# Feed-forward tiles of 128 token rows in place of 256, with two buffers for rows and for outputs

**Profiler page.** The page is one execution under the profiler, slowest core; times in us unless marked ns, Lnnn a source line. Parts: engine busy times, 40 slices in busy tenths (PEclk is TensorE's granted clock), DMA queues, the critical chain, the costliest instruction groups (busy, mean ns, idle before and its releaser), DMA issues.

```text
span 916.0 us, 21411 instructions
## 1 busy us (share of the span) xinstructions
PE 827.0 (90%) x6846; PEld 708.8 (77%) x6847; DVE 466.7 (51%) x1062; ACT 453.9 (50%) x808; POOL 188.2 (21%) x274
## 2 busy tenths in 40 slices
PE   7698579777858989999999999999999999999976
PEld 5476467556537978888888888888888888899855
DVE  4588455544445698753343343343333333335765
ACT  2388445454426545445555555545545555555433
POOL 1000111111120000021211111112211111106775
PEclk9889765566559999999999999999999999999998
DMA  9043322223111100011111111111111111214654
GB/s 336 15 149 126 98 70 82 91 68 104 58 40 48 47 25 25 13 39 50 51 47 46 46 46 46 46 46 54 52 49 51 46 46 46 46 47 136 179 163 144
DMA packets 40734, 66.70 MB, mean 73 GB/s; under 512 B 4742, under 2 KB 30199, under 8 KB 40183
## 3 DMA queue, kind: packets, MB, share of 16 engines
q1 hardware_dynamic: 32999, 44.69, 14.4%
q0 software_dynamic: 7696, 21.51, 9.0%
HBM read 47.57 MB, written 18.61 MB: 72 GB/s over the span
## 4 chain that ended last, share of the span: by engine, by line
PE 62%; issue 16%; DVE 9%; POOL 5%; DMA 4%; ACT 3%; POOLq 0%; ACTq 0%; SPq 0%; DVEq 0%
PE bank L739 26%; PE bank L754 26%; POOL stage L478 3%; DMA stage<-expert_rows,slot_u 3%; PE bank L723 2%; PE bank L633 2%; DVE work L1265 1%; DMA stage<-in_L_ffn_experts_w_dram 1%; DVE xres L1476 1%; ACT work L863 1%; PE bank L614 1%; POOL work L419 1%; POOL asq L408 1%; DVE wts L1122 1%; PE bank L576 1%
## 5 line engine op out<-in xcount | busy, mean ns | idle before, releaser
L754 PE MATMUL bank<-wts,work 128*128 (+1 forms) x2640 | 324.9, 273 | 8.1 <-DVE xres L1273 7.5
L739 PE MATMUL bank<-work,wts 128*128 128x256 f16 x2640 | 326.1, 274 | 1.6 <-DVE work L1162 1.6
L754 PEld LDWEIGHTS bank<-wts,work 128*128 128x128 f16 x2640 | 256.1, 98 | 42.8 <-DVE work L1265 7.6
L985 ACT ACTIVATE work<-bank,tab 128x512 f32<-128x512 f32 x220 | 151.2, 687 | 270.5 <-PE bank L739 240.7
L1265 DVE SCALAR_TENSOR_TENSOR work<-work,tab 128x512 f16<-128x512 f32 x220 | 164.8, 749 | 233.1 <-ACT work L991 232.5
L739 PEld LDWEIGHTS bank<-work,wts 128*128 (+1 forms) x2640 | 256.8, 98 | 32.0 <-issue 2.2
L991 ACT ACTIVATE work<-work,tab 128x512 f16<-128x512 f32 x220 | 158.8, 722 | 39.6 <-ACT work L985 20.7
L463 POOL DMA_INDIRECT work<-ln_rows,idx x78 | 75.1, 962 | 50.4 <-POOL idx L459 31.7
L922 ACT ACTIVATE wts<-bank,wscale 128x512 f16<-128x512 f32 (+1 forms) x72 | 48.5, 676 | 50.2 <-DVE wscale L1114 26.8
L478 POOL DMA_INDIRECT stage<-expert_rows,slot_u x64 | 63.2, 988 | 31.7 <-issue 16.5
L459 POOL COPY idx<-tok 128x2 uint32 (+1 forms) x39 | 7.2, 184 | 300.6 <-PE bank L723 279.3
(11 more groups left out here) (186 smaller groups left out, 705.0 us busy)
## 6 DMA issues: line engine op xcount, KB each, us to landing
expert_rows<-work SPq DMA_DIRECT2D x39, 256.0 KB, 2.1
stage<-in_L_ffn_experts_w_dram SPq DMA_DIRECT2D x8, 1024.0 KB, 5.6
rout<-in_L_ffn_experts_w_dram SPq DMA_DIRECT2D x8, 1024.0 KB, 4.9
xres<-in_x_dram SPq DMA_DIRECT2D x4, 1024.0 KB, 10.8
out_dram<-xres SPq DMA_DIRECT2D x16, 256.0 KB, 2.8
ln_rows<-work SPq DMA_DIRECT2D x24, 128.0 KB, 1.7
work<-ln_rows POOLq DMA_DIRECT2D x11, 256.0 KB, 3.3
work<-ln_rows SPq DMA_DIRECT2D x10, 128.0 KB, 3.0
```

Of the source, the lines that this page charges most:

```text
L739: last = pe.matmul(pH[g][:, r * R:(r + 1) * R], w1_part(off, sw, k, c * P, P), xT[u][:, sx, k, :], start=first, stop=(k == 1 and sw == 1))
L754: last = pe.matmul(pY[:, h * D:(h + 1) * D], hring[:, g, sh, r * R + h * P:r * R + (h + 1) * P], w2_part(off, sw, c), start=first and h == ...
L985: act.activation(sring[:, g % 2, :], pH[g][:, :], ACT.Silu, scale=tab[:, 0, bass.ds(tau, 1)]).then_inc(sm["silu_done"], 1)
```

**Starting point.**

- time, median of 3 runs: 928.7 us (921.1 to 928.74)
- profiled execution: its span: 916.0 us
- busy over the span: TensorE, its weight loads: 827.0 us (90%), 708.8 us
- busy: VectorE, ScalarE, GpSimd: 466.7, 453.9, 188.2 us
- chain that ended last: TensorE 62%, issue 16%, VectorE 9%, GpSimd 5%
- routed stage, 580 to 700 us: TensorE, ScalarE, VectorE, GpSimd: 120.0, 62.0, 46.7, 23.2 us of 120
- clock granted to TensorE, 343 to 860 us: 1.00
- last stage, 860 to 916 us: TensorE, VectorE, GpSimd: 41.5, 35.5, 38.7 us of 56

**Computes.**

```python
def _L0_ffn_ref(x, shared_w1, shared_w2, experts_w1, experts_w2, gate_w):
    ...
    shared = jnp.einsum('td,dh->th', x_flat, shared_w1.T)
    shared = jnp.einsum('th,hd->td', jax.nn.silu(shared), shared_w2.T)
    gate_logits = x_flat @ gate_w.T
    top_k_gates, top_k_idx = jax.lax.top_k(gate_logits, TOP_K)
    top_k_gates = jax.nn.softmax(top_k_gates, axis=1)
    gates = jnp.zeros((T, N_EXPERTS), dtype=x.dtype)
    gates = gates.at[jnp.arange(T)[:, None], top_k_idx].set(top_k_gates)
    h = jnp.einsum('td,ehd->teh', x_flat, experts_w1)
    expert_out = jnp.einsum('teh,edh->ted', jax.nn.silu(h), experts_w2)
    selected = jnp.einsum('ted,te->td', expert_out, gates)
    return (shared + selected).reshape(B, S, D)
x = x + _L0_xattn_ref(ctx_1024, ctx_1024, _layernorm(x, axis=-1), ...)
x = x + _L0_ffn_ref(_layernorm(x, axis=-1), ...)
```

**Change tried.** A tile has 128 rows. There are 32 shared tiles (18 ahead of the routed ones, 14 behind) and 71 routed ones. A tile has two `up` and two `down` groups where it had four and four; an `up` matmul moves 128 columns where it moved 256, a `down` matmul still moves 256. The row buffer `xg`, the output buffer `ybuf` and the output bank `pY` are doubled, each with semaphores of its own, and the hidden ring is indexed by tile parity and group. VectorE copies the transposed rows right behind the first `hidden_low`, and does all `combine` of a tile at its end.

```diff
-    R = 2 * P
+    R = P
     SHARED = B * S // R
     ROUTED = (2 * B * S + E * (R - 1)) // R
-    SH1 = 9
+    SH1 = 18
     SH2 = SHARED - SH1
     NF = SHARED + ROUTED
-    HALVES = 2 * ROUTED
+    RING = 4
     BANKS = HID * R // P // 512
     CB = KH // BANKS
...
-        tok = sb("tok", [P, HALVES], U32)
+        tok = sb("tok", [P, ROUTED], U32)
...
-        hring = work[:, 0:2048].bitcast(F16).rearrange("p (g s n) -> p g s n", g=BANKS, s=2)
+        hring = work[:, 0:2048].bitcast(F16).rearrange("p (g s n) -> p g s n", g=RING, s=2)
         sring = work[:, 2048:3072].rearrange("p (g n) -> p g n", g=2)
-        xT = [work[:, a:a + 512].bitcast(F16).rearrange("p (s k t) -> p s k t", s=2, k=2)
+        xT = [work[:, a:a + 256].bitcast(F16).rearrange("p (s k t) -> p s k t", s=2, k=2)
               for a in (4608, 3072)]
-        xg = work[:, 4096:4608].bitcast(F16).rearrange("p (h d) -> p h d", h=2)
-        ybuf = work[:, 3584:4096]
+        xg = [work[:, a:a + 256].bitcast(F16) for a in (4096, 4352)]
+        ybuf = [work[:, a:a + 256] for a in (3584, 3840)]
...
-        pH = [ps[i] for i in range(BANKS)]
-        pY, pT16 = ps[4], ps[5][:, :].bitcast(F16).rearrange("p (s k t) -> p s k t", s=2, k=2)
-        pPre, pTot, pTok = ps[6], ps[7], ps[6]
+        pH = [ps[i] for i in range(RING)]
+        pY = [ps[4][:, 0:D], ps[6][:, 0:D]]
+        pT16 = ps[5][:, 0:2 * P].bitcast(F16).rearrange("p (s k t) -> p s k t", s=2, k=2)
+        pPre, pTot, pTok = ps[7][:, 0:NT * E], ps[7][:, NT * E:2 * NT * E], ps[7]
...
-            ends = [0] + [min(-(-NT * q // (SH2 - 1)), 2 * (SH1 + q)) for q in range(1, SH2)] + [NT]
+            ends = [0] + [min(-(-NT * q // (SH2 - 1)), SH1 + q) for q in range(1, SH2)] + [NT]
             return range(ends[m - 1], ends[m])
 
         FULL = -(-LN_LAG // JT)
+
+        def landed(i, u):
+
+            return 8 * i + 16 - 8 * u
...
             def store_y(j, u):
                 sp.wait_ge(sm["y_done"], j + SH1 + 1)
-                sp.dma_start(y_dram[bass.ds(j * R, R), :].rearrange("(h p) d -> p h d", p=P),
-                             ybuf.rearrange("p (h d) -> p h d", h=2)).then_inc(sm["y_store"], 16)
+                sp.dma_start(y_dram[bass.ds(j * R, R), :], ybuf[u]).then_inc(y_store[u], 16)
...
             def rows_by_slot(j, u):
-                pool.wait_ge(sm["xg_t"], j + SH1)
+                pool.wait_ge(sm["xg_t"], j + SH1 - 1)
                 alone(pool)
-                pool.tensor_copy(idx[:, :], tok[:, bass.ds(2 * j, 2)]).then_inc(sm["idx_ready"], 1)
+                pool.tensor_copy(idx[:, u:u + 1], tok[:, bass.ds(j, 1)]).then_inc(sm["idx_ready"], 1)
                 pool.wait_ge(sm["idx_ready"], j + 1)
                 alone(pool)
-                for h in range(2):
-                    pool.indirect_dma_start(xg[:, h, :], None, rows_dram,
-                                            bass.IndirectOffsetOnAxis(idx[:, h:h + 1], 0))\
-                        .then_inc(sm["rows_in"], 16)
-
-            tile_pairs(pool, 1, SH1, lambda i, u: rows_in_order(i, i, u))
+                pool.indirect_dma_start(xg[u], None, rows_dram, bass.IndirectOffsetOnAxis(idx[:, u:u + 1], 0))\
+                    .then_inc(rows_in[u], 16)
...
             def transpose_rows(tau, u, by_sp=False):
 
                 if by_sp:
-                    pe.wait_ge(sm["back_rows"], 32 * (tau - SH1 - ROUTED - 1))
+                    pe.wait_ge(back_rows[u], landed(tau - SH1 - ROUTED - 2, u ^ (SH1 + ROUTED) % 2))
                 else:
-                    pe.wait_ge(sm["rows_in"], 32 * tau + 32)
+                    pe.wait_ge(rows_in[u], landed(tau, u))
                 if not isinstance(tau, int) or tau > 0:
                     pe.wait_ge(sm["xt_done"], tau)
                 if isinstance(tau, int) and tau == 1:
                     pe.wait_ge(sm["wlo"], 8 * NS)
-                for h in range(2):
-                    for s in range(2):
-                        for k in range(KD):
-                            last = pe.transpose(pT16[:, s, k, h * P:(h + 1) * P],
-                                                xg[:, h, s * D + k * P:s * D + (k + 1) * P], ident16[:, :])
+                for s in range(2):
+                    for k in range(KD):
+                        last = pe.transpose(pT16[:, s, k, :], xg[u][:, s * D + k * P:s * D + (k + 1) * P],
+                                            ident16[:, :])
                 last.then_inc(sm["xg_t"], 1)
 
             def up(tau, u, g, off):
...
                 n = BANKS * tau + g
                 if g == 0:
                     pe.wait_ge(sm["xt_done"], tau + 1)
-                if not isinstance(tau, int) or tau > 0:
-                    pe.wait_ge(sm["silu_done"], n - BANKS + 1)
+                if not isinstance(tau, int) or tau > 1:
+                    pe.wait_ge(sm["silu_done"], n - RING + 1)
                 for r in range(CB):
                     c = g * CB + r
                     first = True
                     for k in range(KD):
                         for sw, sx in ((0, 0), (0, 1), (1, 0)):
-                            last = pe.matmul(pH[g][:, r * R:(r + 1) * R], w1_part(off, sw, k, c * P, P),
+                            last = pe.matmul(pH[2 * u + g][:, r * R:(r + 1) * R], w1_part(off, sw, k, c * P, P),
                                              xT[u][:, sx, k, :], start=first, stop=(k == 1 and sw == 1))
                             first = False
                 last.then_inc(sm["h_ps"], 1)
 
-            def down(tau, g, off):
+            def down(tau, u, g, off):
 
                 pe.wait_ge(sm["lo_done"], BANKS * tau + g + 1)
-                if g == 0 and (not isinstance(tau, int) or tau > 0):
-                    pe.wait_ge(sm["y_done"], tau)
+                if g == 0 and (not isinstance(tau, int) or tau > 1):
+                    pe.wait_ge(sm["y_done"], tau - 1)
                 for r in range(CB):
                     c = g * CB + r
                     for sw, sh in ((0, 0), (0, 1), (1, 0)):
-                        for h in range(2):
-                            first = g == 0 and r == 0 and sw == 0 and sh == 0
-                            last = pe.matmul(
-                                pY[:, h * D:(h + 1) * D],
-                                hring[:, g, sh, r * R + h * P:r * R + (h + 1) * P],
-                                w2_part(off, sw, c), start=first and h == 0,
-                                stop=(g == BANKS - 1 and r == CB - 1 and sw == 1), skip_group_check=True)
+                        last = pe.matmul(pY[u], hring[:, 2 * u + g, sh, r * R:(r + 1) * R], w2_part(off, sw, c),
+                                         start=(g == 0 and r == 0 and sw == 0 and sh == 0),
+                                         stop=(g == BANKS - 1 and r == CB - 1 and sw == 1))
                 last.then_inc(sm["y_ps"], 1)
...
                 off = now(tau)
+                old = before(tau - 1) if before is not None else None
                 if late:
                     transpose_rows(tau, u)
-                    down(tau - 1, 2, before(tau - 1))
+                    down(tau - 1, 1 - u, 0, old)
                 up(tau, u, 0, off)
                 beside(0)
-                if before is not None:
-                    old = before(tau - 1)
-                    if not late:
-                        down(tau - 1, 2, old)
+                if before is not None and not late:
+                    down(tau - 1, 1 - u, 0, old)
+                if more:
+                    transpose_rows(tau + 1, 1 - u, by_sp)
                 up(tau, u, 1, off)
                 beside(1)
                 if before is not None:
-                    down(tau - 1, 3, old)
-                if more:
-                    transpose_rows(tau + 1, 1 - u, by_sp)
-                up(tau, u, 2, off)
-                beside(2)
-                down(tau, 0, off)
-                up(tau, u, 3, off)
-                beside(3)
-                down(tau, 1, off)
+                    down(tau - 1, 1 - u, 1, old)
...
                     alone(act)
-                    act.activation(sring[:, g % 2, :], pH[g][:, :], ACT.Silu,
+                    act.activation(sring[:, g % 2, :], pH[2 * u + g][:, :], ACT.Silu,
                                    scale=tab[:, 0, bass.ds(tau, 1)]).then_inc(sm["silu_done"], 1)
                     act.wait_ge(sm["silu_done"], n + 1)
-                    if not isinstance(tau, int) or tau > 0:
-                        act.wait_ge(sm["y_ps"], n - BANKS + 1)
+                    if not isinstance(tau, int) or tau > 1:
+                        act.wait_ge(sm["y_ps"], n - RING + 1)
                     alone(act)
-                    act.activation(hring[:, g, 0, :], sring[:, g % 2, :], ACT.Copy,
+                    act.activation(hring[:, 2 * u + g, 0, :], sring[:, g % 2, :], ACT.Copy,
                                    scale=tab[:, 1, bass.ds(tau, 1)]).then_inc(sm["hi_done"], 1)
                     beside(g)
...
```

(155 more changed lines are left out.)

**Predicted.** The prediction took TensorE, without gaps, to bound the routed stage. From 928.7 us it took 35 us for that stage and 1 us more, giving about 893 us, between 882 and 910.

**Effect.** Slower: a run takes 21.0% more time than it did.

The kernel with tiles of 128 rows takes 1119.2 us (1116.7 to 1122.2, 4 runs), beside 924.9 us of the kernel before (a fourth run of 920.2 us brought its median down from 928.7): 1.210 times as long, 95% interval 1.204 to 1.216. It was forecast faster, at 893 us.

A forecast was written before the change was run, and what follows sets the result against it.

The forecast's parts named there:

- 48 x 56 + 24 x 109 + 4 x 56 = 5.5 us: Routed tile of 128 rows on TensorE: 48 up matmuls, 24 down matmuls and 4 transposes at earlier rates take 5.5 us.
- the check that the weight load is no floor: TensorE's up matmuls: 16 matmuls of 78 columns took 36 ns each, so weight loads should hide at 56 ns.
- 71 x 5.5 = 391 us: Routed stage: 71 tiles of 128 rows take 391 us where 39 of 256 took 426, 35 us less.
- strongest way to slower: Routed up matmuls cost 98 ns, not 56, adding 208 us: about 1,101 us; slower by over 1% had chance 0.06.
- Two periods pass between freeing a row buffer and its next use: Row buffers: two periods lie between release and reuse, supporting that the routed stage's gain of 35 us is wholly kept.
- the doubled output bank: Output bank of TensorE: a second one removes a wait, supporting that the routed gain is wholly kept.
- the equal work per row of ScalarE and VectorE: ScalarE and VectorE: work per row stays the same, supporting that the routed gain is wholly kept.
- The 32 shared tiles cost 176 us in place of 16 x 10.93 = 175 us, nothing: Shared stages: 32 tiles of 128 rows cost about what 16 of 256 did, so no change in time.
- perhaps 1 to 3 us: First 18 shared tiles: some stalls on the output bank may go, saving perhaps 1 to 3 us.
- The last stage does not shrink: After the last routed tile: 64 gathers of about 0.99 us run serially on GpSimd, whatever the tile size.

**Why the prediction was wrong.**

Main cause: in the routed stage the stream of instructions of TensorE's sequencer became slower than the array. Weights are addressed by a register there, so each routed tile carries 48 address instructions (32 for `up`, 16 for `down`) and two loads of an offset, whatever its number of rows. With tiles of 256 rows this was hidden; with 128 it sets the pace, 8.57 us a tile where the array needs 5.53. Measured: with constant weight addresses, and matmuls, shapes and order as they were, the kernel with 128 rows takes 900.8 us in place of 1119.2; the same edit leaves the kernel with 256 rows at 924.3, beside 925.8. (Both runs give every routed tile the weights of one expert, so they are measurements and not kernels to use.)

The step that failed is the sum for a routed tile of 128 rows, "48 x 56 + 24 x 109 + 4 x 56 = 5.5 us". It counts the time of the array alone and puts TensorE's stream of instructions at nothing. The 56 ns were taken from transposes, and the check that the weight load is no floor from 16 matmuls of 78 columns. Both kinds have constant addresses. The routed `up` matmuls have address instructions between them, two for three matmuls. One lasts 46 ns, but from its start to the next one's, with the matmuls between, 0.12 to 0.13 us pass: 80 to 85 ns a matmul. This had never been seen unhidden, since a matmul of 256 columns lasts 109 ns. At 128 columns a group of 24 took 1.95 us in place of 1.34: 1.2 us for the two groups of a tile. The rest of the 3.04 us a tile, 1.8 us, lies at the head of the tile. The array idles 1.11 us there, or 1.66 with the turn of the loop (1.28 and 1.83 us by the starts of the matmuls), and the first group takes 2.26 us (604.99 to 607.25) where the second takes 1.95. Two loads at 0.63 us, the price that a run without 34 of them gave, are 1.3 of these 1.8 us. The change also moved one of them: the load for the tile before stood behind the first `up` group and now stands ahead of it, next to the other. No run put it back. So the term "71 x 5.5 = 391 us" measured 608.7.

The term was right as a statement of the array: with constant addresses the stage took 392.5 us. That run came to 900.8 us, inside the range given of 882 to 910, so nearly the whole miss of 226 us is this one term, 218 us.

The prediction's "strongest way to slower" gave 1,101 us, and the time came out near it, by another mechanism. It had each `up` matmul cost the 98 ns of its weight load. In the run with constant weight addresses the weight loads still show 98 ns each, from 510 to 750 us, and still one starts every 56 ns:

```profile
L742 PEld LDWEIGHTS bank<-work,wts 128*128 128x128 f16 x2088 | 122.0, 98 | 1.0
```

That the number came out near is luck and does not confirm its reason.

The Trainium skill, page "TensorE: Matmul & The Clock Gate", section "Back-to-back issue gap", gives about 81 ns per matmul for sustained load-and-matmul streams of 128 columns, and 56 ns for an isolated one. The routed stage shows 81 ns, but in the shared stage, and in the routed one with constant addresses, the same loads and matmuls run at 56 ns, in groups of 24 between groups of 12 matmuls of 256 columns, over hundreds of microseconds. So in this kernel the 81 ns are the pace of the stream with its address instructions, and the weight load, which the page names as the reason, is not what costs. A stream of such matmuls with nothing wider between is in no run here.

The gaps were left out for a like reason. In the kernel before, two offset loads per tile left no gap in a tile of 10.93 us, and the prediction did not ask what had hidden them. With the offset loads kept and constant addresses the kernel took 912.6 us; with the arithmetic kept and 34 of the 142 loads gone it took 1096.3, 0.63 us per load in the routed stage. A load hides when the stream has slack to make up, and is paid when it has none. The Trainium skill, page "Advanced Engine Details and Errata", sections "Sequencer Loop" and "Engine Queue Depths", says that queued instructions wait while the sequencer reads on, and gives TensorE a queue of 64. The runs agree with a queue that hides loads; how deep it is no run here shows.

"Two periods pass between freeing a row buffer and its next use", the doubled output bank, and the equal work per row of ScalarE and VectorE: right. TensorE's `down` groups had waited 7.5 us for VectorE to read the output bank, all in the shared stages, and wait for it no more. With constant addresses TensorE's only wait for another engine in the routed stage was one of 2.6 us.

"The 32 shared tiles cost 176 us in place of 16 x 10.93 = 175 us, nothing", and "perhaps 1 to 3 us" less in front: off by about 9 us. The first shared stage took 123.8 us from its first `up` group (284.84 to 408.67), 116.3 before (276.96 to 393.25), so 7.5 more, where 1 to 3 less was forecast. Its two largest gaps on the timeline are 2.99 us at its second tile, waiting for VectorE's preparation of weights, and 2.70 us at the first routed tile, waiting for VectorE's copy of the transposed rows, where it was 0.55. "The last stage does not shrink": right, from the end of the routed stage to the end of the span 99.3 us (1017.35 to 1116.7), 96.6 before, and the 64 gathers are busy for 64.1 us of it, 63.2 before.

**What to carry to other kernels.**

Making tiles smaller multiplies what is paid per tile, and on an engine at 100% that part may be invisible. Before halving the columns of a matmul, list what TensorE's sequencer does for a tile (address instructions, register loads, branches) and compare its time with the array's new time, not with the old one. Take that time from the starts of the sequencer's instructions and not from their durations alone: here an address instruction lasted 46 ns, and from one to the next the stream took 0.12 to 0.13 us, with 1.5 matmuls between. Take the rate of a short matmul only from rows that have the same kind of address as the code that will run it.

**What was not expected of the hardware.**

- Address instructions of 46 ns, two for three matmuls, stretched 24 matmuls of 128 columns from 1.34 to 1.95 us. Their starts lie 0.12 to 0.13 us apart, beside `up` matmuls of 128 columns and `down` matmuls of 256 alike.
- A load of one number into a TensorE register is 300 ns, with the register operation of 151 ns and the check of 18 ns behind it at least 0.47 us of the sequencer; two of them started 0.6 us apart. Removing one where the stream bounds gained 0.63 us; adding 142 of them where it doesn't cost 11.8 us in all (912.6 against 900.8).
- An estimate of how close the kernel before was: its tile has the same 48 address instructions and two loads, and 24 more pairs of load and matmul. At 36 ns a pair at most (16 matmuls of 78 columns took 0.57 us with their loads), that is 8.57 + 0.86 = 9.4 us of stream beside 10.93 us of array. It leaves out the waits of the four more groups and the four more transposes.
